# Both sequences' score matmuls in one group, masked products behind the projection, projection units over four PSUM banks

## The chip, the cores and the metric

One core of a Trainium2 chip runs the kernel alone. The metric is device time in microseconds (us) of one execution. The kernel before has a median of 1904.95 us over 3 runs (1902.01 to 1908.65). The trace comes from one more execution, of 1907.42 us, whose span on the engines is 1905.6 us.

## The reference

The input x is 32 sequences of 512 tokens with 256 channels. Each token is normalised; the result goes through a state space layer (Mamba) and, beside it, through one of eight experts chosen per token; both are added to x.

```python
xn = _layernorm(x, axis=-1)
xz = jnp.einsum('bld,ed->ble', xn, W_in)             # 1024 columns: x_in and z, 512 each
x_in, z = jnp.split(xz, 2, axis=-1)
xc = silu(conv4(x_in) + conv_b)                      # causal, per channel, 4 taps
ssm = jnp.einsum('bld,ed->ble', xc, W_x)             # B and C (64 states each) and dt
h = A_bar * h + x_t[:, :, None] * (B_t[:, None, :] * dtb)   # along the sequence
y_t = jnp.einsum('bds,bs->bd', h, C_t)
y = (y + xc * D) * silu(z)
out = x + jnp.einsum('bld,od->blo', y, W_out) + expert[argmax(xn @ gate_w + gate_b)](xn)
```

The kernel computes the recurrence over 128 tokens at once as a masked matrix of scores (C of one token against B of another, with the decay between them) times x, and joins the four blocks of a sequence by cross products.

## The kernel before, in words

The 32 sequences are taken as 16 pairs. A step of number n does the first half of the work for pair m = n + 1 (called ab in the code's flags: projection, convolution, token products, exponents, routing) and the second half for pair n (cd: scores, products, gates, output projection). So there are 17 steps: the first, n = -1, has only the first half; n = 0 to 14 are mixed; the last, n = 15, has only the second half. Behind them the tokens, scattered by expert to DRAM, are read back in tiles of 128 and multiplied with the expert's weights; the change leaves that part alone.

Every engine has its own instruction list, written out by hand in a function `step`, and waits for the others by counted semaphores; so the order of the calls in `step` is the order of the work on that engine. PSUM has eight banks of 512 columns, in four pairs: proj, stage, level and yout. Each pair is a ring of two: a new use waits until the use two before has been read.

What a mixed step does around the change:

- **Turned inputs.** TensorE (PE) turns the normalised tokens (`turn_x`) into proj banks; ScalarE (ACT) rounds them to the high part and VectorE (DVE) computes the low part (`low_part`, line 767).
- **Units.** The projection has 16 units (`project` on PE, line 398): sequence ab of the pair, 128 channels c, and isz, which says whether it belongs to x or z. A unit is six matmuls of 512 columns. `UNITS` gives their order. A z unit is read by ACT alone (silu, line 623). An x unit is read by ACT for the first tap and the bias (line 626) and then by DVE for three more taps (`conv`, line 777); only then is its bank free. Two units later ACT applies the silu (`silu_x`, line 633).
- **Scores.** `score` (line 471) computes for one sequence and one of seven levels four blocks of 128 x 64 scores from the factors `fac`. The states of the first sequence lie in partitions 0 to 63 of `fac`, those of the second in 64 to 127, so each matmul uses one half of the array's rows. `mask_level` on DVE (line 809) copies the scores that the level's mask selects into the matrix `gm`, which `clear_gm` (line 794) has set to a diagonal before.
- **Cross products.** `cross` (lines 481 to 485) computes the blocks between different 128-token blocks in two stage banks per sequence; `cross_copy` on ACT (lines 608, 653, 654) copies them into `gm`.
- **Products.** `product_y` (line 494) multiplies `gm` with the turned x (`xct`) for one sequence and 128 channels, into a yout bank. DVE adds and gates (`gate_y`, lines 821 and 824), ACT takes the high part (`gated_high`, line 646), DVE the low part (`gated_low`, line 830), and `product_out` (line 510) projects to the output, again into yout banks, from where DVE adds to the residual (line 837).

On PE the order of a mixed step is: turned inputs; for u = 0 to 6 the score of sequence 0 at level u and unit u, then unit 7; the cross products; for u = 0 to 7 unit 8 + u, the score of sequence 1 at level u (but for u = 7), and after every second unit a product of sequence 0. Then follow the second sequence's turned x, the logits, its products, the token products, exponents and output projections.

```python
for u in range(8):
    if do_cd and u < LEVELS:
        score(n, 0, u)
    if do_ab:
        project(m, u)
```

Of the kernel before, what the change touches and what calls it, by code (L numbers as in the profile page):

```python
# [7 lines left out]
P = 128  # L8
# [10 lines left out]
L = 512  # L19
# [19 lines left out]
LEV = 2 * LEVELS  # L39
# [7 lines left out]
UNITS = [(0, 0, 0), (0, 0, 1), (0, 1, 1), (0, 1, 0), (0, 2, 0), (0, 2, 1), (0, 3, 1), (0, 3, 0),  # L47
         (1, 0, 0), (1, 0, 1), (1, 1, 1), (1, 1, 0), (1, 2, 0), (1, 2, 1), (1, 3, 0), (1, 3, 1)]
# [72 lines left out]
def mamba_moe(nc, x, w_in, w_x, w_out, conv, a_row, gate_w, gate_b, ew, eb, smap, mask, ident_d, upper_d,  # L121
# [13 lines left out]
    with ExitStack() as ctx:  # L135
# [74 lines left out]
        proj_bank, stage_bank, level_bank, yout_bank = (banks(n) for n in ("proj", "stage", "level", "yout"))  # L210
# [142 lines left out]
        def _(pe):  # L353
# [9 lines left out]
            def proj_begin(m, k):  # L363

                at, w = (k - 2, m) if k >= 2 else (k - 2 + PROJ, m.plus(-1))
                u = at - TURNS
                if u >= 0 and UNITS[u][2]:
                    after(pe, z_done, w.count(2 * CD, OF_KIND[u]))
                else:
                    after(pe, proj_done, w.count(DONE, TURNS + OF_KIND[u] if u >= 0 else at + 1))  # L370
                return proj_bank[k % 2]

            stage = Use(stage_bank, stage_full, stage_copied)
            level = Use(level_bank, level_full, level_done)
            yout = Use(yout_bank, yout_full, yout_done)

            def turn_x(m, ab, k):
# [4 lines left out]
                ps = proj_begin(m, u)  # L382
# [4 lines left out]
            def project(m, u):  # L387
# [5 lines left out]
                ps = proj_begin(m, TURNS + u)  # L393
# [94 lines left out]
            def product_y(n, ab, c):  # L488
                if c == 0:
                    after(pe, level_done, n.count(LEV, (ab + 1) * LEVELS))  # L490
# [24 lines left out]
            def step(n, do_ab, do_cd):  # L515
# [699 lines left out]
```

## Time and profile before

| | |
|---|---|
| median of 3 runs | 1904.95 us |
| profiled execution | 1907.42 us |
| its span on the engines | 1905.6 us |
| PE matmul busy | 1756.2 us, 92% |
| DVE busy | 1224.4 us, 64% |
| ACT busy | 706.1 us, 37% |
| PE L471, scores | 1792 passes, busy 250.9 us |
| DVE L809, masked copies | 224, busy 115.8 us |

A row of the timeline has the start and the length in us, the engine, the line of the kernel, the operation, the tile written and the tiles read, the shape and the count of instructions merged into it; in square brackets follows how long the engine was idle before it, and what ended that. PEld is PE's loading of weights, which has its own rows beside those of the matmuls. A row of groups has busy time in us and the mean of one instruction in ns, then the idle time before them. A matmul of fp32 operands has two rows of each kind, since it is done in two passes; "x8" for `score` is four matmuls. The length of a single PE row includes what the pipeline takes, so the distance between starts tells what a matmul costs.

### The profile page before, as it was taken

Reading aid. Unit: us, or ns where it says so; the run is one execution under the profiler, and the core shown is the slowest. Engines: PE = TensorE matmul, PEld = TensorE weight load, DVE = VectorE, ACT = ScalarE, POOL = GpSimd, SP = SyncE. Lnnn points to the kernel's source line nnn. Section 1 sums busy time; section 2 is a strip of 40 time slices with the busy share of each in tenths; the row PEclk is TensorE's granted clock in tenths of the full one; section 3 lists DMA queues with packets and bytes.
Section 4 is the critical chain, followed back from the end, with each engine's and each line's share of the span. In section 5 each row is a group of like instructions: output and inputs, shape, how many; then the busy total and the mean of one; then the engine's idle time right before and its main releaser. Section 6 shows DMA issues by size and latency. Waiting matters only on the chain. (4 is left out here: it accounts for less than half of the span.)

```text
span 1905.6 us, 31979 instructions
## 1 busy us (share of the span) xinstructions
PE 1756.2 (92%) x9744; PEld 1392.2 (73%) x9745; DVE 1224.4 (64%) x2930; ACT 706.1 (37%) x1419; POOL 482.3 (25%) x483
## 2 busy tenths in 40 slices
PE   5799999999999999999999999999999997977877
PEld 4677777777877787778777877777777876766655
DVE  4767676666767676767666767666676757454544
ACT  3434444433444343434434344434344432122221
POOL 1111303030303030302121120303030304355565
PEclk9899999999999999999999999999999997988888
DMA  4010202020202011110102020202020102477775
GB/s 129 6 39 1 89 1 89 1 91 1 89 1 91 1 51 39 43 49 28 62 19 73 4 86 2 90 1 89 1 89 1 68 0 87 144 229 229 222 226 172
DMA packets 97503, 130.22 MB, mean 68 GB/s; under 512 B 12796, under 2 KB 83967, under 8 KB 97216
## 3 DMA queue, kind: packets, MB, share of 16 engines
q1 hardware_dynamic: 77664, 75.43, 13.2%
q0 software_dynamic: 19680, 52.79, 7.7%
q8 instruction: 85, 1.39, 0.3%
q14 instruction: 74, 0.61, 0.1%
HBM read 75.41 MB, written 53.81 MB: 68 GB/s over the span
## 5 line engine op out<-in xcount | busy, mean ns | idle before, releaser
L777 DVE SCALAR_TENSOR_TENSOR xc<-proj,convs,xc 128x511 f32<-128x511 f32 (+2 forms) x384 | 287.1, 748 | 178.9 <-ACT xc L626 165.8
L494 PE MATMUL yout<-gm,xct 128*128 128x512 f32 (+3 forms) x1024 | 298.5, 440 | 0.7 <-issue 0.7
L471 PEld LDWEIGHTS level<-fac 64*128 64x128 f32 x1792 | 221.1, 192 | 84.7 <-issue 82.2
L494 PEld LDWEIGHTS yout<-gm,xct 128*128 128x128 f32 x1024 | 184.8, 191 | 109.7 <-issue 63.4
L471 PE MATMUL level<-fac 64*128 64x64 f32 x1792 | 250.9, 282 | 10.4 <-DVE gm L809 10.4
L398 PE MATMUL proj<-xt_hi,win_hi 128*128 128x512 f32 x512 | 227.2, 444 | 8.4 <-DVE xc L777 7.6
L1114 POOL DMA_INDIRECT xs_dram<-xn,pos x128 | 126.6, 989 | 335.4 <-DVE pos L917 301.3
L398 PE MATMUL proj<-xt_lo,win_hi 128*128 128x512 f32 x512 | 204.5, 399 | 0.0
L398 PE MATMUL proj<-xt_hi,win_lo 128*128 128x512 f32 x512 | 203.9, 398 | 0.0
L626 ACT ACTIVATE xc<-proj,convs 128x512 f32<-128x512 f32 x128 | 99.5, 777 | 238.4 <-PE proj L398 238.4
L821 DVE SCALAR_TENSOR_TENSOR xc<-xc,convs,yout 128x512 f32<-128x512 f32 x128 | 95.5, 746 | 125.1 <-PE yout L494 125.0
L1099 POOL TENSOR_SCALAR var_eps<-mv 128x8 f32<-128x8 f32 x16 | 3.9, 241 | 636.3 <-DVE mv L751 636.3
L809 DVE COPY_PREDICATED gm<-masks,level 128x256 f32<-128x256 uint8 x224 | 115.8, 517 | 74.8 <-PE level L471 69.7
L1169 POOL DMA_INDIRECT out_x<-xc,pos x136 | 135.6, 997 | 101.7 <-DVE pos L1085 64.1
L623 ACT ACTIVATE gz<-proj 128x512 f32<-128x512 f32 x128 | 76.4, 597 | 217.5 <-PE proj L398 217.4
L510 PE MATMUL yout<-wout_hi,gy_hi 128*128 128x256 f32 x512 | 147.5, 288 | 1.3 <-DVE res L837 1.0
L510 PE MATMUL yout<-wout_hi,gy_lo 128*128 128x256 f32 x512 | 145.7, 285 | 0.0
L510 PE MATMUL yout<-wout_lo,gy_hi 128*128 128x256 f32 x512 | 145.4, 284 | 0.0
L1114 POOL DMA_INDIRECT rs_dram<-res,pos x128 | 123.0, 961 | 61.2 <-issue 37.8
L398 PEld LDWEIGHTS proj<-xt_hi,win_hi 128*128 128x128 f32 x512 | 97.2, 190 | 39.1 <-DVE xc L777 10.6
L738 ACT ACTIVATE xc<-proj 128x256 f32<-128x256 f32 x136 | 50.7, 383 | 193.1 <-PE proj L583 192.3
L412 PE MATMUL stage<-wx,xc 128*128 128x129 f32 x1024 | 117.1, 274 | 0.4 <-ACT lgt L608 0.4
(167 smaller groups left out, 3178.5 us busy)
## 6 DMA issues: line engine op xcount, KB each, us to landing
xn<-xs_dram SPq DMA_DIRECT2D x136, 128.5 KB, 3.0
xc<-rs_dram SPq DMA_DIRECT2D x136, 128.0 KB, 3.2
xn<-in_x SPq DMA_DIRECT2D x16, 1024.0 KB, 7.9
res<-in_x SPq DMA_DIRECT2D x16, 1024.0 KB, 5.7
out_x<-xc,pos POOLq DMA_INDIRECT x136, 3.7
xs_dram<-xn,pos POOLq DMA_INDIRECT x128, 2.6
rs_dram<-res,pos POOLq DMA_INDIRECT x128, 2.4
xc<-in_ew SPq DMA_DIRECT2D x1, 2048.0 KB, 19.0
```

Of the source, the lines that this page charges most:

```text
L398: ins = pe.matmul(ps[:, :], wi[:, k, w], xi[:, k, ab, :], start=(n == 0), stop=(n == 3 * KD - 1))
L412: ins = pe.matmul(ps[:, s * w:(s + 1) * w], blk(xc[m.par], ab, j)[:, c, :], wx[:, c, :], start=(c == 0), stop=(c == CD - 1))
L471: ins = pe.matmul(ps[:, j * P // 2:(j + 1) * P // 2], kq, right, start=True, stop=True)
L494: ins = pe.matmul(ps[:, j * P:L], xct[:, j, c * P:(c + 1) * P], gm[:, ab, j * L:(j + 1) * L - j * P], start=(j == 0), stop=(j == KB - 1))
L510: ins = pe.matmul(ps[:, s * DM:(s + 1) * DM], g[:, c, :], w[:, c, :], start=(k == 0), stop=(k == 3 * CD - 1))
L623: act.activation(gz[m.par][:, c, ab, :], proj_bank[u % 2][:, :], ACT.Silu).then_inc(z_done, 1)
L626: act.activation(xc[m.par][:, c, ab, :], proj_bank[u % 2][:, :], ACT.Identity, scale=convs[:, c, DC - 1:DC], bias=convs[:, c, DC:DC + 1]). ...
L777: ins = dve.scalar_tensor_tensor(out_c[:, s:L], proj_bank[u % 2][:, 0:L - s], convs[:, c, DC - 1 - s:DC - s], out_c[:, s:L], ALU.mult, ALU ...
L809: dve.copy_predicated(right, masks[:, l * w:(l + 1) * w].rearrange("p (g h) -> p g h", h=h).unsqueeze(1) .to_broadcast([P, KB, g, h]), lev ...
L821: dve.scalar_tensor_tensor(y, y, convs[:, c, DC + 1:DC + 2], yout_bank[u % 2][:, :], ALU.mult, ALU.add).then_inc(yout_done, 1)
L1114: pool.indirect_dma_start(dst, bass.IndirectOffsetOnAxis(ap=pos[pair.par][:, q:q + 1], axis=0), rows_sb[:, q, :], None).then_inc(sent, 16)
L1169: pool.indirect_dma_start(out[:, :], bass.IndirectOffsetOnAxis(ap=tok_i[r], axis=0), rs_t[r], None, bounds_check=T - 1, oob_is_err=False). ...
```

## The change

The level banks become one tensor of two banks, one bank per sequence. `scores(n, l)` replaces `score(n, ab, l)`: for each of four blocks it issues the matmul of sequence 0 and then that of sequence 1, each into its own bank, 16 passes in all; it waits for the masked copy of the level before. `mask_level` copies both banks in one instruction of 512 columns. `UNITS` becomes the plain order, x and z in turn. A unit no longer uses the two proj banks but one of four, the two yout banks and the two proj banks in rotation (`unit_bank`). All 16 units come in one run with a group of scores behind every even unit up to unit 12; the cross products and all four products of sequence 0 come behind them. On ACT `cross_copy` and `gated_high` come behind the last unit and the last silu; on DVE both clearings of `gm` come before the third low part, and the gates of sequence 0 behind the last convolution.

```diff
-LEV = 2 * LEVELS
+LEV = LEVELS
+SLOT = 2
-UNITS = [(0, 0, 0), (0, 0, 1), (0, 1, 1), (0, 1, 0), (0, 2, 0), (0, 2, 1), (0, 3, 1), (0, 3, 0),
-         (1, 0, 0), (1, 0, 1), (1, 1, 1), (1, 1, 0), (1, 2, 0), (1, 2, 1), (1, 3, 0), (1, 3, 1)]
+UNITS = [(ab, c, z) for ab in range(2) for c in range(CD) for z in range(2)]
...
-        proj_bank, stage_bank, level_bank, yout_bank = (banks(n) for n in ("proj", "stage", "level", "yout"))
+        proj_bank, stage_bank, yout_bank = (banks(n) for n in ("proj", "stage", "yout"))
+        unit_bank = yout_bank + proj_bank
+        level_two = ctx.enter_context(nc.psum_tensor("level", [P, 2, 512], F32))
+        level_bank = [level_two[:, ab, :] for ab in range(2)]
...
-                ps = proj_begin(m, TURNS + u)
+                if u >= 4:
+                    unit_done(m, u - 4)
+                elif u >= 2:
+                    after(pe, proj_done, m.count(DONE, u + 1))
+                else:
+                    after(pe, yout_done, m.plus(-2).count(YOUT, YOUT - 1 + u))
+                ps = unit_bank[u % 4]
...
-            def score(n, ab, l):
+            def scores(n, l):
 
                 after(pe, kq_ready, n.count(LEVELS, l + 1))
-                ps = level.begin(n, LEV, ab * LEVELS + l)
+                after(pe, level_done, n.count(LEV, l))
                 for j in range(KB):
-                    kq = fac[ab * DS:(ab + 1) * DS, l, j * P:(j + 1) * P]
-                    right = kq.rearrange("p (g t h) -> p g t h", t=2, h=1 << l)[:, :, 1, :]
-                    ins = pe.matmul(ps[:, j * P // 2:(j + 1) * P // 2], kq, right, start=True, stop=True)
+                    for ab in range(2):
+                        kq = fac[ab * DS:(ab + 1) * DS, l, j * P:(j + 1) * P]
+                        right = kq.rearrange("p (g t h) -> p g t h", t=2, h=1 << l)[:, :, 1, :]
+                        ins = pe.matmul(level_bank[ab][:, j * P:j * P + P // 2], kq, right, start=True, stop=True)
                 ins.then_inc(level_full, 1)
...
-                for u in range(8):
-                    if do_cd and u < LEVELS:
-                        score(n, 0, u)
+                for u in range(16):
                     if do_ab:
                         project(m, u)
+                    if do_cd and u % SLOT == 0 and u // SLOT < LEVELS:
+                        scores(n, u // SLOT)
                 if do_cd:
                     cross(n, 0), cross(n, 1)
-                for u in range(8):
-                    if do_ab:
-                        project(m, 8 + u)
-                    if do_cd and u < LEVELS:
-                        score(n, 1, u)
-                    if do_cd and u % 2:
-                        product_y(n, 0, u // 2)
+                    for c in range(CD):
+                        product_y(n, 0, c, do_ab)
...
-                    units(m, range(8))
-                if do_cd:
-                    cross_copy(n, 0), cross_copy(n, 1)
+                    units(m, range(16))
...
+                if do_cd:
+                    cross_copy(n, 0), cross_copy(n, 1)
+                    for c in range(CD - 1):
+                        gated_high(n, 0, c)
...
-                                    .to_broadcast([P, KB, g, h]),
-                                    level_bank[u % 2][:, 0:KB * w].rearrange("p (j g h) -> p j g h", j=KB, h=h)
-                                    ).then_inc(level_done, 1)
+                                    .to_broadcast([P, 2 * KB, g, h]),
+                                    level_two[:, :, :].rearrange("p a (j r) -> p (a j) r", j=KB)[:, :, 0:w]
+                                    .rearrange("p k (g h) -> p k g h", h=h)).then_inc(level_done, 1)
...
-                for u in range(8):
-                    if do_cd and u < LEVELS:
-                        mask_level(n, 0, u)
+                for u in range(16):
+                    if do_cd and u % SLOT == 1 and u // SLOT < LEVELS:
+                        mask_level(n, u // SLOT)
                     if do_ab:
                         project(m, u)
```

Three places where instructions move. Register instructions and equal rows that follow are left out.

PE, from a score to the products of a mixed step; `level` is a score's bank, `proj` and `yout` are the banks of units and products. Before:

```order
L471 MATMUL level<-fac 128x64 x4
L494 MATMUL yout<-gm,xct 128x512
L494 MATMUL yout<-gm,xct 128x384
L494 MATMUL yout<-gm,xct 128x256
L494 MATMUL yout<-gm,xct 128x128
L398 MATMUL proj<-xt_hi,win_hi 128x512
L398 MATMUL proj<-xt_lo,win_hi 128x512
L398 MATMUL proj<-xt_hi,win_lo 128x512
```

The same engine with the change, from the last group of scores on:

```order
L481 MATMUL level<-fac 128x64 x8
L407 MATMUL yout<-xt_hi,win_hi 128x512
L407 MATMUL yout<-xt_lo,win_hi 128x512
L407 MATMUL yout<-xt_hi,win_lo 128x512
L407 MATMUL proj<-xt_hi,win_hi 128x512
L407 MATMUL proj<-xt_lo,win_hi 128x512
L407 MATMUL proj<-xt_hi,win_lo 128x512
L491 MATMUL stage<-fac 128x128
L492 MATMUL stage<-kx,fac 128x256
L494 MATMUL stage<-kx,fac 128x256
L495 MATMUL stage<-fac 128x128
L506 MATMUL yout<-gm,xct 128x512
```

A group now holds eight matmuls, units write yout banks as well, and no product stands between units any more.

DVE, from the clearing of `gm` on, at the start of a mixed step (L777 and L778 are the convolution, L809 and L810 the masked copy). Before:

```order
L794 TENSOR_SCALAR gm<-ident,diag 128x128 x4
L767 TENSOR_TENSOR xt_lo<-proj,xt_hi 128x512
L809 COPY_PREDICATED gm<-masks,level 128x4x64
L777 SCALAR_TENSOR_TENSOR xc<-proj,convs,xc 128x511
L777 SCALAR_TENSOR_TENSOR xc<-proj,convs,xc 128x510
L777 SCALAR_TENSOR_TENSOR xc<-proj,convs,xc 128x509
L809 COPY_PREDICATED gm<-masks,level 128x4x32x2
L809 COPY_PREDICATED gm<-masks,level 128x4x16x4
L809 COPY_PREDICATED gm<-masks,level 128x4x8x8
```

With the change:

```order
L796 TENSOR_SCALAR gm<-ident,diag 128x128 x4
L768 TENSOR_TENSOR xt_lo<-proj,xt_hi 128x512
L778 SCALAR_TENSOR_TENSOR xc<-yout,convs,xc 128x511
L778 SCALAR_TENSOR_TENSOR xc<-yout,convs,xc 128x510
L778 SCALAR_TENSOR_TENSOR xc<-yout,convs,xc 128x509
L810 COPY_PREDICATED gm<-masks,level 128x8x64
L778 SCALAR_TENSOR_TENSOR xc<-proj,convs,xc 128x511
L810 COPY_PREDICATED gm<-masks,level 128x8x32x2
```

Each masked copy has eight blocks for four and stands behind a convolution; convolutions read yout and proj banks in turn.

ACT, around the copies of the cross products (L608, L653 and L654 before; L623 is the silu of z, L626 the first tap, L633 the silu of x). Before:

```order
L633 ACTIVATE xc<-xc 128x512
L626 ACTIVATE xc<-proj,convs 128x512
L608 ACTIVATE gm<-stage 128x384
L653 ACTIVATE gm<-stage 128x256
L654 ACTIVATE gm<-stage 128x128
L623 ACTIVATE gz<-proj 128x512
```

With the change, where L640 is the silu of x, L630 that of z, L615, L660 and L661 are the copies and L653 is the high part of a gate:

```order
L640 ACTIVATE xc<-xc 128x512
L630 ACTIVATE gz<-proj 128x512
L615 ACTIVATE gm<-stage 128x384
L660 ACTIVATE gm<-stage 128x256
L661 ACTIVATE gm<-stage 128x128
L653 ACTIVATE gy_hi_50<-gz 128x512
```

The copies stood in the middle of the units, behind the tap of unit 7; now they stand behind the silu of the last x unit.

## Rows read from the trace of the kernel before

**Rows 1.** Page, part 1: busy us of each engine, share of the span

```profile
PE 1756.2 (92%) x9744; PEld 1392.2 (73%) x9745; DVE 1224.4 (64%) x2930; ACT 706.1 (37%) x1419; POOL 482.3 (25%) x483
```

**Rows 2.** Stretch of a mixed step: length, busy us PE, PEld, DVE, ACT, POOL, clock

```profile
891.00:992.00 101.00, 96.75 (x563) 76.55 (x561) 69.24 (x156) 40.57 (x80) 20.60 (x21) 1.00 0.13 43
```

**Rows 3.** Timeline of PE in a mixed step

```profile
899.81 0.39 PE L398 MATMUL proj<-xt_hi,win_lo 128*128 128x512 f32 x1
...
900.51 0.39 PE L398 MATMUL proj<-xt_hi,win_lo 128*128 128x512 f32 x1
900.83 1.10 PE L471 MATMUL level<-fac 64*128 64x64 f32 x8
...
903.46 1.10 PE L471 MATMUL level<-fac 64*128 64x64 f32 x8
```

**Rows 4.** Timeline of PE in the last step

```profile
1592.60 2.00 PE L471 MATMUL level<-fac 64*128 64x64 f32 x16
1605.00 8.76 PE L471 MATMUL level<-fac 64*128 64x64 f32 x40 [10.40 <-DVE gm L809]
1613.56 0.74 PE L481 MATMUL stage<-fac 64*128 64x128 f32 x2
...
1618.51 3.51 PE L471 MATMUL level<-fac 64*128 64x64 f32 x16
...
1635.70 2.42 PE L494 MATMUL yout<-gm,xct 128*128 128x512 f32 x8
1637.96 1.04 PE L461 MATMUL stage<-ident,xc 128*128 128x128 f32 x8
```

**Rows 5.** Timeline of PE, the logits that are turned

```profile
968.75 1.95 PE L435 MATMUL stage<-ident,lgt 8*128 8x8 f32 x16
```

**Rows 6.** Timeline of DVE and ACT at the start of a mixed step

```profile
895.86 1.29 DVE L767 TENSOR_TENSOR xt_lo<-proj,xt_hi 128x512 fp32r<-128x512 f32 x2 [1.23 <-ACT xt_hi L615]
...
897.07 0.72 DVE L809 COPY_PREDICATED gm<-masks,level 128x256 f32<-128x256 uint8 x1
...
898.31 0.78 ACT L626 ACTIVATE xc<-proj,convs 128x512 f32<-128x512 f32 x1 [1.99 <-PE proj L398]
...
899.12 2.31 DVE L777 SCALAR_TENSOR_TENSOR xc<-proj,convs,xc 128x511 f32<-128x511 f32 x3 [1.33 <-ACT xc L626]
```

**Rows 7.** Timeline at the cross products

```profile
915.36 0.49 PE L481 MATMUL stage<-fac 64*128 64x128 f32 x2
...
916.32 0.49 ACT L608 ACTIVATE gm<-stage 128x384 f32<-128x384 f32 x1
...
916.86 0.29 PEld L481 LDWEIGHTS stage<-fac 64*128 64x128 f32 x2
```

**Rows 8.** Groups of DVE and ACT: busy us, mean ns of one, idle before

```profile
L809 DVE COPY_PREDICATED gm<-masks,level 128x256 f32<-128x256 uint8 x224 | 115.8, 517 | 74.8 <-PE level L471 69.7 <-DVE gm L809 0.5
...
L633 ACT ACTIVATE xc<-xc 128x512 f32<-128x512 f32 x128 | 79.7, 623 | 1.2 <-DVE xc L777 1.2
...
L767 DVE TENSOR_TENSOR xt_lo<-proj,xt_hi 128x512 fp32r<-128x512 f32 x64 | 41.3, 685 | 24.8 <-ACT xt_hi L615 24.8
...
L794 DVE TENSOR_SCALAR gm<-ident,diag 128x128 f32<-128x128 f32 x128 | 28.0, 287 | 0.0
```

**Rows 9.** Groups of DVE for a product

```profile
L824 DVE TENSOR_TENSOR gz<-gz,xc 128x512 f32<-128x512 f32 x128 | 97.0, 758 | 4.4
...
L821 DVE SCALAR_TENSOR_TENSOR xc<-xc,convs,yout 128x512 f32<-128x512 f32 x128 | 95.5, 746 | 125.1 <-PE yout L494 125.0
...
L830 DVE TENSOR_TENSOR gy_lo<-gz,gy_hi 128x512 fp32r<-128x512 f32 x128 | 86.0, 681 | 0.0
```

**Rows 10.** Stretches behind the turned states of two steps

```profile
871.30:878.10 6.80, 6.12 (x25) 5.26 (x24) 6.53 (x15) 3.15 (x7) 0.89 (x1) 0.50 0.00 0
972.50:979.30 6.80, 5.42 (x37) 4.64 (x37) 6.56 (x17) 3.32 (x9) 0.09 (x1) 1.00 0.00 1
```

**Rows 11.** Groups of PE in the first step

```profile
L398 PE MATMUL proj<-xt_hi,win_hi 128*128 128x512 f32 x32 | 15.2, 476 | 8.2 <-DVE xc L777 7.6 <-DVE xt_lo L767 0.7
```

More of the change, by code:

```diff
@@ L361, in begin, with unit_done @@
                     return self.banks[(pair.off * per + k) % 2]
[L363 to L368, printed above, removed]
-                else:
-                    after(pe, proj_done, w.count(DONE, TURNS + OF_KIND[u] if u >= 0 else at + 1))
-                return proj_bank[k % 2]
+            def unit_done(m, u):
+                if UNITS[u][2]:
+                    after(pe, z_done, m.count(2 * CD, OF_KIND[u]))
+                else:
+                    after(pe, proj_done, m.count(DONE, TURNS + OF_KIND[u]))
             stage = Use(stage_bank, stage_full, stage_copied)
-            level = Use(level_bank, level_full, level_done)
             yout = Use(yout_bank, yout_full, yout_done)
@@ L381, in turn_x @@
                     after(pe, xn_ready, m.count(1, 1))
-                ps = proj_begin(m, u)
+                if u < 2:
+                    unit_done(m.plus(-1), 4 * CD - 2 + u)
+                else:
+                    after(pe, proj_done, m.count(DONE, u - 1))
+                ps = proj_bank[u % 2]
                 for j in range(KB):
@@ L486, in cross, with product_y @@
                           stop=True).then_inc(stage_full, 1)
-            def product_y(n, ab, c):
+            def product_y(n, ab, c, with_ab=False):
+                if with_ab and ab == 0 and c < 2:
+                    unit_done(n.plus(1), 4 * CD - 4 + c)
                 if c == 0:
-                    after(pe, level_done, n.count(LEV, (ab + 1) * LEVELS))
+                    after(pe, level_done, n.count(LEV, LEVELS))
                     after(pe, stage_copied, n.count(STAGE, (C_TRB if ab else C_XB)  + (KB if ab else 0)))
@@ L622, in unit @@
                 if isz:
[L623 removed]
+                    act.activation(gz[m.par][:, c, ab, :], unit_bank[u % 4][:, :], ACT.Silu).then_inc(z_done, 1)
                 else:
[L626 removed]
+                    act.activation(xc[m.par][:, c, ab, :], unit_bank[u % 4][:, :], ACT.Identity,
                                    scale=convs[:, c, DC - 1:DC], bias=convs[:, c, DC:DC + 1]).then_inc(tap_ready, 1)
@@ L665, in step @@
                     high_part(m, 2), high_part(m, 3)
-                    units(m, range(8))
-                if do_cd:
-                    cross_copy(n, 0), cross_copy(n, 1)
-                if do_ab:
-                    units(m, range(8, 11))
-                for c in range(CD):
-                    if do_cd and c < CD - 1:
-                        gated_high(n, 0, c)
-                    if do_ab:
-                        units(m, range(11 + 2 * c, min(13 + 2 * c, 16)))
-                if do_ab:
+                    units(m, range(16))
                     for v in range(2 * CD):
@@ L796, in clear_gm, with mask_level @@
                 ins.then_inc(gm_cleared, 1)
-            def mask_level(n, ab, l):
-                u = ab * LEVELS + l
-                after(dve, level_full, n.count(LEV, u + 1))
+            def mask_level(n, l):
+                after(dve, level_full, n.count(LEV, l + 1))
                 if l:
-                    after(dve, level_done, n.count(LEV, u))
+                    after(dve, level_done, n.count(LEV, l))
                 else:
-                    after(dve, gm_cleared, n.count(2, ab + 1))
+                    after(dve, gm_cleared, n.count(2, 2))
                 dve.wait_ge(large_ready, 1)
@@ L956, in step @@
                 if do_cd:
-                    clear_gm(n, 1)
-                for u in range(8):
-                    if do_ab:
-                        project(m, 8 + u)
-                    if do_cd and u < LEVELS:
-                        mask_level(n, 1, u)
-                    if do_cd and u % 2:
-                        gate_y(n, 0, u // 2)
-                        if u > 1:
-                            gated_low(n, 0, u // 2 - 1)
+                    for c in range(CD):
+                        gate_y(n, 0, c)
+                        if c:
+                            gated_low(n, 0, c - 1)
                 if do_ln:
```

10 lines of the change are left out of this document (5 added, 5 removed).

## The prediction

> **What bounds the kernel now.** Read the busy shares first: TensorE (PE) is busy for 92% of the span, VectorE (DVE) for 64%, ScalarE (ACT) for 37% [rows 1]. The expert tiles behind the last step are left alone. So the stretch to read is the mixed step, of which there are 15 (n = 0 to 14), about 100 us each; in the one shown PE is busy for 96.75 of 101 us, at a granted clock of 1.00, which is 2.4 GHz [rows 2]. The timeline of PE inside one shows no gaps: a score of one sequence and one level, a unit of the projection, the next score, and so on [rows 3]. Its two prices come from there. Within a unit the matmuls from 899.81 to 900.51 start 0.70 us apart with two others between them, 0.233 us each, so six take 1.40 us. From score to score is 903.46 - 900.83 = 2.63 us. A score therefore costs PE 2.63 - 1.40 = 1.23 us, and there are 14 in a step.
>
> What is in these 1.23 us? Eight passes (four matmuls, each in two passes). In the last step two scores stand together and 16 passes take 2.00 us, against 1.10 for eight [rows 3, 4]: 0.90 for eight more, 0.1125 us a pass. The other 0.33 us is entering and leaving, paid once per score. A pass loads 128 columns of weights and then streams 64 columns. The small matmuls that turn the logits stream 8 columns instead of 64, and 16 of their passes take 1.95 us, as long as 16 passes of scores [rows 4, 5]. So it is the weight load that sets the pass, and the stream lies behind it. At the lower clock the same pass costs 8.76 / 40 = 0.22 us [rows 4]: the load goes with the clock, it is not the issue of instructions.
>
> **The change part by part.** *Scores.* One group of 16 passes replaces two of eight: seven groups in a step for 14. The loads of the two sequences go to different halves of the array (rows 0 to 63 and 64 to 127) and their results to different banks. No row shows two loads to different halves next to each other without a wait: the only such place, between the two cross products, starts 0.05 us after ACT's copy ended [rows 7]. So the price of the group has to be bounded. Lower end: the two halves load at the same time, 8 x 0.1125 + 0.33 = 1.23 us. Upper end without a new cost: loads one after the other, 16 x 0.1125 + 0.33 = 2.13 us. I take the lower end, because the load is the only thing that sets a pass and the two halves share neither the rows of the array, nor the partitions they read, nor a bank. That saves 7 x 1.23 = 8.6 us a step.
>
> The Trainium skill (TensorE: Matmul & The Clock Gate, Part 3, on what overlaps) says that a weight load runs beside a matmul in flight only when their row groups differ. The rows disagree for loads of the same group, since the 8-column and the 64-column passes cost the same [rows 4, 5]; by that rule the pair would gain what a stream now costs, but by the rows no stream is left to hide, and the sum would stay at the upper end, 1893 us for 1805, which is the first rival. The Trainium skill (TensorEngine Tiling (Array Packing), Tiling Modes, Key Properties) says that different tiles can run weight loads and matmuls in parallel; whether that covers two loads no run here shows, and if it does the sum is mine.
>
> *Scores wait for masks.* A level now takes both banks, so the scores of level l wait for the masked copy of level l-1, and DVE does that copy behind a convolution. The chain from the end of the unit with the convolution: ACT's first tap 0.78, three convolution steps 2.31, the copy, and some 0.15 for the hops [rows 6]. The copy has 512 columns for 256. DVE takes 0.287 us for 128 columns and 0.685 for 512, about 0.27 per 256 more. The copy takes 0.517 in the mean of the seven levels, 0.72 in the two finest, so 0.43 in the other five [rows 6, 8]; these become 0.70, and the fine ones something between 0.99 and twice 0.72; I take 1.3, since their price goes with the short runs they write. The chain is then 4.55 us for the first two levels and 3.95 for the others. PE has 1.23 + 2 x 1.40 = 4.03 us of work in that time. It waits some 0.6 us once (a late start delays the next chain too, so the second fine level adds nothing), and the other five levels are a tie, for which I put 0.1 us each. Cost 1.1 us a step; bounds 0 and 2.
>
> *Products and cross products behind the projection.* ACT copies the cross products only behind the last unit, and behind the silu that waits for the last convolution. From the end of unit 14: tap 0.78, convolution 2.31, silu 0.62, first copy 0.49, hops 0.2, in all 4.4 us. PE meanwhile has unit 15 (1.40), 0.1 for entering and the first cross product (1.50) [rows 6 to 8]. The second cross product needs the bank that this copy frees, so PE waits 1.4 us that it does not wait now. The four products cost 2.26 us each (1635.70 to 1637.96, with the step to the next work [rows 4]), now back to back with two banks: DVE needs 0.75 + 0.76 for the gate and 0.68 for the low part, 2.19 [rows 9], a tie; bounds 0 and 0.5 a step, taken as 0.
>
> *Hidden.* The second clearing of gm (four instructions of 0.29 us [rows 8]) now comes before the third low part, where DVE waits 1.23 us for ACT today [rows 6]; uncovered it would cost 1.1. Units 0 and 1 use the products' banks and so wait for the last two residuals, but in DVE's order these stand before the low parts that unit 0 needs anyway. One copy per level for two takes some 0.16 us a level off DVE, which is not the bound here.
>
> Per mixed step: 8.6 - 1.1 - 1.4 = 6.1 us, times 15 = 92 us.
>
> *First step.* It has no scores. PE waits there 7.6 us for convolutions [rows 11], because a unit needs the bank of the unit two before; with four banks it has two units more (2.8 us) of room. I take all of it, 8 us with the restarts; bounds 0 and 10.
>
> *Last step.* It has no units, and one level's scores must wait for the copy of the level before. From 1605.00, when DVE's first copy is done, to 1637.96 it takes 33 us now [rows 4]. After: the first copy 0.6 later; six rounds of eight passes' time at the lower clock (1.75), entering (0.5) and the copy with hops (0.8), 18.3; cross products 4.95 as now; four products 9.0. Sum 33: no change, bounds 3 either way.
>
> Sum: 92 + 8 = 100 us off the profiled execution's 1907.4, that is 1807; the median of the runs shown lies 2.5 us below that execution: **1805 us**.
>
> **The rivals.**
> 1. *The loads stay one after the other.* For it: in before every load waits for the one ahead, a fixed 0.11 us. Against: all of those go to the same half. The groups then save only the entering, 7 x 0.33 = 2.3 us a step; a slot of 4.93 us covers the copies, the 1.4 us at the cross products stays: 0.9 x 15 = 14. First step 8 off, last step 10 more (six rounds with 16 passes at the lower clock, 1.7 us longer each). 11 off: 1893 us.
> 2. *Each change of half costs as much as a change between unit and score* (slower). A matmul of two passes for one sequence, then one for the other: seven changes in a group, at half of 0.33 us. Group 2.13 + 1.16 = 3.29 us for 2.46 now, so 5.8 us a step more, and 1.4: 108 us, with the first step off and some 17 on the last, about 2022 us. It decides from 0.02 us per change on: 784 changes in the program eat the 11 us of rival 1 and 6 more at 0.022. For it: entering does cost 0.17. Against: that is a change of the array's shape, which the two halves share. The Trainium skill (TensorEngine Tiling (Array Packing), Key Properties) says that a change of the tiling mode drains the engine and a change of the tile alone does not; by that this rival falls, and the 0.33 us agrees with its first half.
> 3. *The clock falls once more in each step.* Today PE's clock stands at 0.50, 1.2 GHz, for 6.8 us behind the turned logits and states of one step, and at 1.00 in the same stretch of the next [rows 10]. If the 1.4 us wait between cross products of 64 rows does the same, half of 6.8 us is lost 15 times, 51 us: 1856. Against: in the second of these stretches PE is idle for 1.4 of 6.8 us too, and the clock holds.
> 4. *The change does not do what it says*: the loads overlap, but DVE's copies cost twice what they do now, 1.44 us for every level. The chain is then 4.7 us against 4.03, and PE waits 0.65 us in every second slot, 1.5 us a step more than in my sum: 1828. DVE itself, with 2.5 us for a convolution beside the copy, becomes the limit from 1.5 us per copy on; at 2.5 us nothing would be left.
>
> **How the numbers follow.** Mine 0.53, between 1785 (no wait in the slots) and 1845 (loads that overlap by half: group 1.68, 4.0 us a step). Rivals 3 and 4 together 0.11, at 1856 and 1828. Rival 1 0.21: with the first step and entering it is faster by 0.6%, but terms of both signs are small there, so I give 0.14 of it to faster, 0.06 to no change and 0.01 to slower. Rival 2 0.15, of which 0.02 is no change. Three runs spread by 0.35%, so 0.3% (5.7 us) is about what can be told from no change. Faster 0.78, within 0.3% 0.08, slower 0.14. The range leaves out rival 2 and the far ends: 1783 to 1900.
>
> **What would show it.** Right: a slot of two units and one group near 4.1 us on PE, with 16 passes within some 1.3 us; idle of about 1.4 us before the second cross product, put down to ACT; a mean copy near 0.87 us; no wait of PE for convolutions in the first step; steps of some 94 us. Wrong: 16 passes in 2 us (rival 1) or 3 (rival 2); PE waiting for DVE's copy in every slot (rival 4); new entries at the lower clock behind the cross products (rival 3).

## The result and the profile after

The changed kernel takes **1816.71 us** (median of 5 runs, 1807.39 to 1821.42) against 1904.95 before: a ratio of **0.953** (95% interval 0.951 to 0.955). The forecast was 1805 in a range of 1783 to 1900.

First the page of the changed kernel, part 1 and three groups of part 5 (the masked copy is line 810 now, the scores are line 481):

```profile
PE 1625.6 (90%) x9744; PEld 1293.8 (72%) x9745; DVE 1209.3 (67%) x2818; ACT 709.8 (39%) x1419; POOL 483.6 (27%) x483
...
L481 PEld LDWEIGHTS level<-fac 64*128 64x128 f32 x1792 | 114.4, 194 | 67.8 <-issue 67.8
...
L481 PE MATMUL level<-fac 64*128 64x64 f32 x1792 | 129.4, 285 | 27.6 <-DVE gm L810 27.6
...
L810 DVE COPY_PREDICATED gm<-masks,level 128x512 f32<-128x512 uint8 x112 | 98.5, 879 | 14.0 <-PE level L481 13.8
```

PE is busy for 131 us less than before, with the same 9744 matmuls [rows 1]. Where that comes from shows in the timeline of PE in one mixed step (start, length, line, count, idle before it and what ended it; the units of the projection are left out):

```profile
836.45 1.11 PE L481 MATMUL level<-fac 64*128 64x64 f32 x16
841.04 1.11 PE L481 MATMUL level<-fac 64*128 64x64 f32 x16 [0.48 <-DVE gm L810]
845.10 1.11 PE L481 MATMUL level<-fac 64*128 64x64 f32 x16
...
861.24 1.11 PE L481 MATMUL level<-fac 64*128 64x64 f32 x16
866.67 0.48 PE L491 MATMUL stage<-fac 64*128 64x128 f32 x2
...
869.60 0.49 PE L491 MATMUL stage<-fac 64*128 64x128 f32 x2 [1.36 <-ACT gm L615]
...
871.10 10.58 PE L506 MATMUL yout<-gm,xct 128*128 128x512 f32 x32
881.52 1.04 PE L470 MATMUL stage<-ident,xc 128*128 128x128 f32 x8
```

Sixteen passes take 1.11 us, as long as eight did [rows 3]. In the window of the weight loads inside one group (length, busy us, loads, granted clock, DMA share, GB/s) eight loads start within 0.44 us, in pairs that start 0.007 us apart, 0.11 us from pair to pair:

```profile
853.16:853.60 0.44, 0.43 (x8) 1.00 0.83 298
```

So two loads run at the same time; whether it is the two halves of the array that allow it is tested below. The groups stand 4.03 to 4.06 us apart, which is two units and 1.23 us. There is one wait for a masked copy, in front of the second group, and one of 1.36 us for ACT in front of the second cross product.

The windows of the four parts of the program (length, busy us of PE, PEld, DVE, ACT, POOL, granted clock, DMA share, GB/s), before: the first step; 14 mixed steps; the last mixed step and the last step; the expert tiles:

```profile
15.30:86.30 71.00, 55.15 (x238) 41.35 (x238) 40.55 (x92) 30.57 (x58) 8.54 (x7) 0.90 0.08 24
86.30:1491.60 1405.30, 1360.34 (x7812) 1079.40 (x7812) 958.63 (x2166) 569.42 (x1120) 276.99 (x272) 0.99 0.13 42
1491.60:1660.70 169.10, 154.87 (x881) 125.07 (x879) 102.26 (x229) 51.97 (x102) 55.84 (x58) 0.92 0.25 80
1660.70:1905.60 244.90, 185.80 (x818) 146.35 (x816) 115.66 (x413) 50.71 (x136) 138.25 (x139) 0.87 0.69 212
```

and after:

```profile
15.20:72.60 57.40, 49.74 (x239) 39.54 (x239) 40.91 (x92) 30.61 (x58) 8.56 (x7) 0.94 0.09 29
72.60:1400.50 1327.90, 1256.41 (x7811) 1001.54 (x7812) 945.48 (x2068) 572.43 (x1120) 277.28 (x272) 0.98 0.13 44
1400.50:1564.00 163.50, 139.39 (x881) 111.69 (x879) 100.49 (x215) 52.15 (x102) 56.03 (x58) 0.90 0.26 83
1564.00:1805.50 241.50, 180.02 (x818) 141.04 (x816) 115.14 (x413) 51.15 (x136) 139.16 (x139) 0.88 0.71 215
```

The first step lost 13.6 us, the 14 mixed steps 77.4, the stretch with the last step 5.6, the tiles, which the change doesn't touch, 3.4. That is 100 us between the two profiled executions. The one of after, 1807.39, is the fastest of its five runs: its mean granted clock is 0.955, the others have 0.945 to 0.950. So the mixed steps have to be looked at by their clock. Five stretches like these stand behind the cross products of five of the 15 steps (window, busy PE, granted clock):

```profile
393.90:400.70 6.80, 6.80 (x16) 0.50 0.00 0
588.40:591.80 3.40, 3.40 (x6) 0.52 0.00 0
871.70:875.10 3.40, 3.40 (x9) 0.52 0.00 0
967.30:974.10 6.80, 6.80 (x15) 0.51 0.00 0
1158.40:1165.20 6.80, 6.80 (x16) 0.51 0.00 0
```

Each begins 0.3 to 2.3 us behind the end of the wait of 1.36 us, and PE is busy through all of it, with matmuls that take twice their time. Before, the clock fell in mixed steps almost only at the exponents, in five of them [rows 10].

### The profile page after: what moved, and what is told of

Its sections match the earlier page's. It is cut to its first block and busy times, and to the rows that moved or that the text cites. A ratio compares the mean times of both kernels' runs of the same rounds, so it can differ in the third digit from the quotient of the medians.

```text
span 1805.5 us, 31537 instructions
## 1 busy us (share of the span) xinstructions
PE 1625.6 (90%) x9744; PEld 1293.8 (72%) x9745; DVE 1209.3 (67%) x2818; ACT 709.8 (39%) x1419; POOL 483.6 (27%) x483
## 3 DMA queue, kind: packets, MB, share of 16 engines
q8 instruction: 83, 1.36, 0.3%
## 5 line engine op out<-in xcount | busy, mean ns | idle before, releaser
L778 DVE SCALAR_TENSOR_TENSOR xc<-yout,convs,xc 128x511 f32<-128x511 f32 (+2 forms) x192 | 143.7, 749 | 66.2 <-ACT xc L633 61.6
L778 DVE SCALAR_TENSOR_TENSOR xc<-proj,convs,xc 128x511 f32<-128x511 f32 (+2 forms) x192 | 143.8, 749 | 61.8 <-ACT xc L633 57.2
L481 PEld LDWEIGHTS level<-fac 64*128 64x128 f32 x1792 | 114.4, 194 | 67.8 <-issue 67.8
L481 PE MATMUL level<-fac 64*128 64x64 f32 x1792 | 129.4, 285 | 27.6 <-DVE gm L810 27.6
L653 ACT ACTIVATE gy_hi<-gz 128x512 fp32r<-128x512 f32 x128 | 78.5, 624 | 162.9 <-DVE gz L825 162.9
L421 PEld LDWEIGHTS stage<-wx,xc 128*128 128x128 f32 x1024 | 115.6, 191 | 0.8 <-issue 0.8
L615 ACT ACTIVATE fac<-stage 128x384 f32<-128x384 f32 x192 | 85.8, 487 | 67.5 <-PE stage L456 66.0
L407 PE MATMUL yout<-xt_hi,win_hi 128*128 128x512 f32 x256 | 109.8, 429 | 0.0
L810 DVE COPY_PREDICATED gm<-masks,level 128x512 f32<-128x512 uint8 x112 | 98.5, 879 | 14.0 <-PE level L481 13.8
L407 PE MATMUL proj<-xt_hi,win_hi 128*128 128x512 f32 x256 | 106.5, 416 | 0.0
```

Source lines behind the costliest of these rows:

```text
L407: ins = pe.matmul(ps[:, :], wi[:, k, w], xi[:, k, ab, :], start=(n == 0), stop=(n == 3 * KD - 1))
L421: ins = pe.matmul(ps[:, s * w:(s + 1) * w], blk(xc[m.par], ab, j)[:, c, :], wx[:, c, :], start=(c == 0), stop=(c == CD - 1))
L481: ins = pe.matmul(level_bank[ab][:, j * P:j * P + P // 2], kq, right, start=True, stop=True)
L615: act.activation(out_ap, in_ap, fn, **kw).then_inc(stage_copied, 1)
L778: ins = dve.scalar_tensor_tensor(out_c[:, s:L], unit_bank[u % 4][:, 0:L - s], convs[:, c, DC - 1 - s:DC - s], out_c[:, s:L], ALU.mult, ALU ...
L810: dve.copy_predicated(right, masks[:, l * w:(l + 1) * w].rearrange("p (g h) -> p g h", h=h).unsqueeze(1) .to_broadcast([P, 2 * KB, g, h]), ...
```

## The experiments

All are compared with the kernel before, run beside them, which stayed within 0.03% of its 1904.95. The table is for reading along. "Cross" counts the mixed steps of 15 in which the granted clock stands at 0.50 behind the cross products; the step is the mean of 14 in the profiled execution.

| kernel | median us | ratio, 95% interval | group us | step us | cross |
|---|---|---|---|---|---|
| the change | 1816.7 | 0.951 to 0.955 | 1.11 | 94.9 | 5 |
| sequences apart | 1865.4 | 0.975 to 0.981 | 1.60 | 98.5 | 9 |
| one half only | 1929.4 | 1.011 to 1.015 | 2.00 | 102.0 | 14 |
| two by two | 1837.1 (one run) | | 1.16 | 96.8 | 14 |
| first step on two banks | 1832.8 | 0.960 to 0.965 | 1.11 | 95.2 | 7 |
| cross copies first | 1781.8 | 0.935 to 0.938 | 1.11 | 92.9 | 0 |
| pairing alone | 1796.4 | 0.942 to 0.945 | 1.11 | 93.6 | 0 |
| + exponents in four banks | 1767.8 | 0.928 to 0.930 | 1.11 | 92.3 | 0 |
| + two pairs in the last step | 1762.0 | 0.924 to 0.927 | 1.11 | 92.3 | 0 |
| + residual first | 1754.0 | 0.919 to 0.922 | 1.11 | 91.8 | 0 |

**What makes sixteen passes as short as eight: one half only.**

```diff
-                        kq = fac[ab * DS:(ab + 1) * DS, l, j * P:(j + 1) * P]
+                        kq = fac[0:DS, l, j * P:(j + 1) * P]
```

> The changed kernel, but the scores of both sequences read the factors of the first sequence (partitions 0 to 63) and still go alternately to the two banks; the scores of the second sequence are left out of the result. Theory (it is the two halves that load together): 16 passes in about 2.0 us, 1885 to 1915 us as with the sequences one after the other. Rival (the alternating banks are what lets the passes overlap, not the halves): 16 passes in 1.1 us, 1817 within 6 us.

The timeline of PE, one group of it:

```profile
395.71 2.00 PE L481 MATMUL level<-fac 64*128 64x64 f32 x16
```

The weight loads in it, as above:

```profile
395.70:396.25 0.55, 0.54 (x5) 1.00 0.36 127
```

2.00 us, with the banks still alternating, and five loads in 0.55 us for eight in 0.44. It is the halves, not the banks. (The half of the array and the partitions that a load reads change together here, so these two are not told apart.) The time, 1929 us, lies above the range. Each step is 7.2 us longer than with both halves (102.0 for 94.9), of which the groups explain 7 x 0.89 = 6.2; 14 steps instead of 5 show the fallen clock behind the cross products.

**Must the two loads be neighbours? Sequences apart, and two by two.**

```diff
-                for j in range(KB):
-                    for ab in range(2):
+                for ab in range(2):
+                    for j in range(KB):
```

> The changed kernel, but within a group of 16 passes the four matmuls of sequence 0 come first, then the four of sequence 1, so that neighbouring loads go to the same half of the array except at one place in the middle. Theory (the halves load at the same time only when their loads are neighbours in the program): the 16 passes take about 2.0 us for 1.11, a slot 4.9 us for 4.03. 0.9 x 7 x 15 = 94 us longer, less the 15 us in which the scores of mixed steps wait for masks today, and 6 to 10 us on the last step: 1885 to 1915 us, about 1900. Rival (putting the 16 passes together is enough, or a queue of loads is reordered): 16 passes in 1.1 us, 1817 within 6 us.

Both theories missed: the group takes 1.60 us, between them. The windows of the weight loads inside one group tell why (loads in the column PEld; one that straddles a border counts in both):

```profile
289.75:290.25 0.50, 0.50 (x5) 1.00 0.00 0
290.25:290.56 0.31, 0.31 (x8) 1.00 0.88 317
290.56:291.09 0.53, 0.53 (x8) 1.00 0.17 62
```

Five loads start alone in the first 0.50 us, 0.11 apart. The sixth record starts at 290.254, only 0.06 behind the fifth, and from there two rows of loads run side by side, each at its 0.11 us, until the first is through. I read the second row as sequence 1 (the records don't say which half they load). With 0.49 us more in 7 groups of 15 steps, 51 us, the time of 1865 us is explained. So, by this reading, sequence 1 begins when sequence 0 has four passes behind it and the fifth in hand: a load for the free half goes ahead, but from a short distance. The next kernel tests that distance with the order two matmuls of one sequence, two of the other:

```diff
-                for j in range(KB):
-                    for ab in range(2):
+                for j, ab in ((0, 0), (1, 0), (0, 1), (1, 1), (2, 0), (3, 0), (2, 1), (3, 1)):
+                    if True:
```

> The changed kernel, but within a group two matmuls (four passes) of sequence 0, then two of sequence 1, and so on. With the sequences wholly apart a group took 1.60 us: the first load of the second sequence started 0.50 us after the first load, when the fifth of the first sequence's eight passes loaded. Theory (the queue hands out passes about four ahead of the one that loads, and a load starts when the other half is free): four passes ahead is enough here, 16 passes in 1.11 to 1.25 us, 1817 to 1830. Rival (only loads that are neighbours overlap): three overlaps in a group, 1.7 us, 1865 to 1880.

```profile
281.48 1.16 PE L481 MATMUL level<-fac 64*128 64x64 f32 x16
```

1.16 us: four passes of distance are bridged. The theory holds for the group; the time, 1837 us in one run, is 7 us above its range. In that run the clock stands at 0.50 behind the cross products in 14 steps, and at the exponents in 14 as well, for five and five in the change.

**What the wait at the cross products costs: cross copies first.**

```diff
                     units(m, range(16))
+                if do_cd:
+                    cross_copy(n, 0), cross_copy(n, 1)
+                if do_ab:
                     for v in range(2 * CD):
                         if X_UNIT[v] > 15 - LAG:
                             silu_x(m, v)
                 if do_cd:
-                    cross_copy(n, 0), cross_copy(n, 1)
```

> The changed kernel, but ScalarE copies both cross products before the silu of the last convolution instead of behind it. Theory (the wait of 1.36 us before the second cross product is for that order, and the wait is what lets the clock fall behind it): the wait falls under 0.4 us, 15 x 1.0 to 1.36 = 15 to 20 us; the five stretches at granted clock 0.50 behind the cross products (27 us, half of it lost) go as well, 13 us: 1784 to 1789 us. Rival A (the cross products of 64 rows themselves bring the clock down): the wait goes and the five stretches stay, 1797 to 1802. Rival B (the silu that is now later holds up the token products or the gate): the gain is given back there, 1812 to 1820.

The timeline of PE there, in the profiled execution:

```profile
851.94 0.59 PE L494 MATMUL stage<-kx,fac 64*128 64x256 f32 x2
852.37 0.38 PE L495 MATMUL stage<-fac 64*128 64x128 f32 x2
852.68 0.49 PE L491 MATMUL stage<-fac 64*128 64x128 f32 x2
...
854.24 8.90 PE L506 MATMUL yout<-gm,xct 128*128 128x512 f32 x32
862.98 1.04 PE L470 MATMUL stage<-ident,xc 128*128 128x128 f32 x8
```

No wait, and four products in 8.74 us (854.24 to 862.98) for 10.42 in the step shown above (871.10 to 881.52). The clock fell behind the cross products in none of 15 steps, though the same matmuls of 64 rows stand there: it is the wait. The median falls by 35 us, to 2 us below the theory's range, a step of the profiled execution by 2.0, of which the wait is 1.36. Stretches at 0.50 now stand in 11 steps at the exponents, where the change has five. They cost less than half their length there: the shortest steps of this kernel take 90.9 us without such a stretch and 92.3 with one of 6.8 us, and in the one shown PE is busy for 6.04 of 6.80 us:

```profile
1168.00:1174.80 6.80, 6.04 (x25) 5.52 (x25) 6.56 (x16) 2.51 (x5) 0.14 (x1) 0.50 0.00 0
```

**What the four banks do for the first step: two banks there.**

```diff
-                if u >= 4:
+                if first and u >= 2:
+                    unit_done(m, u - 2)
+                elif u >= 4:
...
-                        project(m, u)
+                        project(m, u, not do_cd)
```

> The changed kernel, but in the first step alone (the one without scores) each unit waits until the unit two before it is through, as with two banks; everywhere else four banks. Theory (the four banks took 8.2 us of waits for convolutions out of the first step, and with them 5 us of matmuls that ran at granted clock 0.50 behind these waits): first step 71 us for 57.3, 1830 us. Rival (only the waits belong to the banks, the clock in the first step has another cause): the units run at 1.00 in spite of the waits, first step 65 to 66 us, 1825 us. A third: nothing of the 13.7 us comes from the banks, 1817.

Two groups of PE in the first step (busy us, mean ns, idle before):

```profile
L409 PE MATMUL yout<-xt_hi,win_hi 128*128 128x512 f32 x16 | 8.4, 524 | 5.6 <-DVE xc L780 5.6
...
L409 PE MATMUL proj<-xt_hi,win_hi 128*128 128x512 f32 x16 | 6.8, 422 | 3.8 <-DVE xc L780 3.8
```

The waits are back, 9.4 us, and so are the slow matmuls: in the change these groups take 6.9 and 6.3 us, with no idle time (both are shown below). The first step is 71.6 us long and the median 16 us higher. The theory holds: the four banks are worth the waits and the low clock behind them.

**The pairing alone.** The order of the kernel before, two projection banks, products between the units, scores of both sequences in groups that alternate between two pairs of banks:

```diff
+                after(pe, level_done, n.count(LEV, max(l - 1, 0)))
...
                 for u in range(8):
                     if do_cd and u < LEVELS:
-                        score(n, 0, u)
+                        scores(n, u)
...
-                    if do_cd and u < LEVELS:
-                        score(n, 1, u)
```

> The pairing of the scores alone: order of units, two projection banks and places of the products and cross products as in the kernel before; only the scores of a level are of both sequences (a group of 16 passes behind no unit or one unit, levels 0 to 6 in the first half of the projection), written alternately to the pair of level banks and to the pair of product banks, with one masked copy for both. Theory (the gain of a mixed step is the pairing's, and the rest of the change only makes room for it): 16 passes in 1.11 us, 6.4 to 8.6 us off a mixed step, no 1.4 us wait at the cross products; the first step stays at 71 us, the last is 8 us shorter: 1770 to 1805 us. Rival (without a slot of two units the scores wait for the masked copies): waits for copies of 0.5 us and more in five of the seven levels, 3 to 5 us a step given back, 1815 to 1850 us.

The waits of PE for a masked copy, for the exponents and in the units (total, times, longest):

```profile
PE stage L449 <- ACT fac L611: 18.1, 45, 1.1
...
PE proj L400 <- DVE xc L780: 13.6, 22, 1.8
PE level L476 <- DVE gm L812: 11.8, 1, 11.8
```

1796 us, 20 us faster than the whole change. With two pairs no score waits in a mixed step (the one wait is in the last step), and there is no wait at the cross products. Against the change, in the profiled executions, the first step is 12 us longer, the 14 mixed steps are 18 shorter together, and the stretch with the last step, where the groups alternate too, is 8 shorter. So the slot of two units and the products behind the projection were not needed for the gain: as the change has them, they cost the wait in every mixed step and the clock behind it in some. It is the wait that costs, not the order: with the cross copies first (1782 us) the moved order is the faster of the two, in the profiled executions by 12 us in the first step and 10 in the 14 mixed steps, less 8 in the stretch with the last step.

**On from there.** The remaining waits were taken one by one, each on top of the one before, beginning with the exponents on top of the cross copies first:

```diff
+        def exp_bank(m, e):
+            return level_bank[e % 2] if e % 4 > 1 else stage_bank[(m.off * STAGE + B_EXP + e) % 2]
...
-                ps = stage.begin(m, STAGE, B_EXP + e)
+                k = B_EXP + e
+                after(pe, stage_copied, m.count(STAGE, k - 3 if e >= 4 else k - 1 if e < 2 else B_EXP - 1))
+                ps = exp_bank(m, e)
```

> The kernel in which ScalarE copies both cross products before the last silu, and in which the twelve exponent tiles of a step also rotate through four banks (the two stage banks and the two level banks, which no score holds at that time) where they had two. Theory (TensorE's 20 us of waits for ScalarE's exponent copies, and the stretches at granted clock 0.50 that stand at 72 to 76 us of eleven steps, both hang on having two banks): the waits fall by 13 to 20 us and most of these stretches go, another 10 to 20 us: 1742 to 1760 us. Rival (VectorE bounds that stretch: TensorE then waits for the gated products instead, and the clock falls at that wait): 1775 to 1785 us, no change against 1782.

```profile
PE yout L527 <- DVE res L845: 26.6, 14, 2.2
```

Neither theory alone: the waits for ACT are gone, but a wait for DVE's residual takes their place, 1.9 us in each of 14 steps. The median is 14 us lower. In the profiled executions 8 of these lie in the 14 mixed steps, 2 in the stretch with the last step and 4 in the tiles, which the edit leaves alone. The windows of the 14 mixed steps, without and with the four banks:

```profile
72.00:1372.30 1300.30, 1251.28 (x7812) 1002.23 (x7813) 947.75 (x2073) 574.00 (x1120) 277.12 (x272) 0.98 0.14 45
71.50:1363.90 1292.40, 1233.50 (x7811) 1000.36 (x7812) 944.90 (x2068) 568.85 (x1120) 276.83 (x272) 0.98 0.13 45
```

PE is busy for 18 us less with the same matmuls and idle for 10 more. So what is gained there goes with the clock: at the exponents it stands at 0.50 for 17 us instead of 65, and for 17 new ones behind the wait for the residual.

```diff
...
-                after(pe, level_done, n.count(LEV, l))
...
+                after(pe, level_done, n.count(LEV, max(l - 1, 0) if last else l))
+                two = pairs[l % 2] if last else level_two
...
```

> The kernel with the exponent tiles in four banks, and in the last step alone the groups of scores go alternately to the level pair and to the product pair, so that a group waits for the copy of the level two before. Theory (in the last step TensorE and VectorE take turns, 1.0 us of wait behind every group): level 1 runs before the long wait, five groups stand behind it for six, without waits between them; from the first masked copy to the cross products 9 to 10 us for 17.5: 7 to 9 us less than the kernel without it. Rival (VectorE's copies bound it): 7 copies of 0.7 to 1.3 us, 6 us, so not they; if the groups run longer than 1.97 us at the lower clock, 3 us less.

```profile
1469.69 1.98 PE L490 MATMUL level<-fac 64*128 64x64 f32 x16 [12.39 <-DVE gm L822]
1471.42 1.95 PE L490 MATMUL yout<-fac 64*128 64x64 f32 x16
...
1478.25 0.74 PE L500 MATMUL stage<-fac 64*128 64x128 f32 x2
```

8.6 us from the first masked copy to the cross products, where 9 to 10 were expected. The stretch with the last step is 9.6 us shorter in the profiled executions; the medians differ by 5.8, where 7 to 9 were expected.

```diff
+                if do_cd:
+                    add_residual(n, 1)
                 if do_ln:
                     ln_apply(l, first=do_ln == "first")
-                if do_cd:
-                    add_residual(n, 1)
```

> The kernel with the cross products copied first, the exponent tiles in four banks and the two pairs of banks in the last step; in addition VectorE adds the second residual of a step ahead of the eight normalising instructions (2.66 us) instead of behind them. Theory (the fourth output product waits 1.7 to 2.2 us for that residual in 14 steps, 26.8 us, because VectorE does the normalising first): the wait goes; VectorE has no idle time in that stretch, so the low parts that the next projection needs come no earlier, and about half is given back there: 0.7 to 1.2 us a step, 1745 to 1753 us. Rival (VectorE bounds the whole stretch): all of it is given back as a wait of the next step's first unit for its low part, 1758 to 1764 us, no change against 1762.

```profile
PE proj L391 <- DVE xt_lo L779: 20.1, 16, 1.8
```

The wait for the residual (26.8 us) is gone and most of it returns as a wait for DVE's low part, 20 us, more than the half that the theory gave back. The median falls by 8, to 1 us above the theory's range and 4 below the rival's. This is the best version, **1754.0 us**, 0.921 of the kernel before. Of what PE still waits for in that stretch, this wait for DVE is the longest.

## Why the prediction was right, and where it was off

- **The group of scores: right, to the hundredth.** 1.23 us with entering and leaving were forecast for 16 passes; the slots of 4.03 to 4.06 us less 2.80 for two units are 1.23 to 1.26. That the load sets the pass and that the halves share nothing carried it, and the one half only shows it. Rivals 1 and 2 fall. Rival 4 falls with the copy in the next point. The Trainium skill (TensorEngine Tiling (Array Packing), Tiling Modes, Key Properties) says that different tiles can run weight loads and matmuls in parallel; the prediction left open whether that covers two loads, and it does here.
- **Waits for masks: 1.1 us forecast, 0.6 measured.** The wait at the fine level came, 0.48 in the step shown; of the 27.6 us in 21 waits, 18.4 are in the last step (six, of which three are shown below), and the other 15, one a step, make 0.61 each. (The prediction's own chain gives 4.55 - 4.03 = 0.52, nearer than the 0.6 that it took.) The five ties at 0.1 cost nothing. The copy was 0.88 in the mean for 0.87, 1.31 at most for 1.3.
- **The cross products: right.** 1.36 for 1.4 us. A step with neither a fallen clock nor the idle time of 1.5 to 2.5 us ("issue") that stands between two steps in five places of both kernels is 92.3 us long where it was 99.0: 6.7, which is 8.6 - 0.6 - 1.36. The forecast was 6.1. The four products behind it ran without a wait, as taken.
- **Rival 3 happened, in part.** It was given a price of 51 us, for all steps. In the profiled execution it struck five steps, 27 us at the lower clock, half of it lost. With the exponents there are 65 us at 0.50 in the 14 mixed steps for 34 before; half of the 31 more is 15 us, so 14 x 6.7 = 93 becomes about the 77 of the windows. The argument against it, that PE idles 1.4 of 6.8 us elsewhere and the clock holds [rows 10], was one row and not enough: the same place falls in other steps. This term, taken as 0 in the sum, is the step that failed, by some 14 us in the profiled execution.
- **The first step: 8 us forecast, 13.6 measured.** The waits were 8.2 us, as read [rows 11]. What was not read is that the matmuls behind them ran at the lower clock: the rows of the projection's 96 matmuls add up to 44.2 us before and 39.2 after. The upper bound of 10 was too low for that. Two of their six groups after, in the first step:

```profile
L407 PE MATMUL yout<-xt_hi,win_hi 128*128 128x512 f32 x16 | 6.9, 432 | 0.0
...
L407 PE MATMUL proj<-xt_hi,win_hi 128*128 128x512 f32 x16 | 6.3, 394 | 0.0
```
- **The last step: 0 forecast, right.** From 1508.61, when the first masked copy is done, to 1541.23 it takes 32.6 us for 33. The timeline of PE after:

```profile
1508.61 1.98 PE L481 MATMUL level<-fac 64*128 64x64 f32 x16 [12.68 <-DVE gm L810]
1512.20 1.97 PE L481 MATMUL level<-fac 64*128 64x64 f32 x16 [1.62 <-DVE gm L810]
1515.20 1.97 PE L481 MATMUL level<-fac 64*128 64x64 f32 x16 [1.03 <-DVE gm L810]
...
1541.23 1.04 PE L470 MATMUL stage<-ident,xc 128*128 128x128 f32 x8
```

So the sum of 100 us, which the profiled execution meets, is met by errors that cancel: 9 too many in the mixed steps and the last, 9 too few in the first step and the tiles (the 3.4 us of the tiles were not followed up). That it fits to the microsecond is luck.

The 11.7 us between 1805 and 1816.7 come from the last line of the sum: it put the median 2.5 us below the profiled execution, as before, and it lies 9.3 above. The four executions that were not profiled have the lower mean clock. In which stretches theirs stood lower is not on record. With the cross copies first the median lies 1 us from the profiled execution (1781.8 and 1780.9), which speaks for the wait at the cross products and does not show it. Which steps are struck stays open: where the wait stands the clock fell in 5, 7, 9, 14 and 14 of 15 steps in five kernels, where it doesn't, in 0 of 15 in five and in the kernel before.

## What to carry to other kernels

When small matmuls cost what their weight load costs, look for two that use different halves of the array and set them next to each other: here the second load was free (16 passes in 1.11 us for eight in 1.10). Then give the engine which must read the result time, by a second pair of banks or by moving other work, and look for the wait that such a move makes on PE: it is paid twice where the clock falls behind it. After each gain read the waits again: here the wait for ACT at the exponents came back as one for DVE's residual, and that as one for its low part.

## What was not expected of the hardware

- By the two orders tried, a load for the free half goes ahead of loads for the busy one from four passes away (group 1.16 us) and not at once from eight (it starts 0.50 us late, 0.06 us behind the fifth of the busy half's loads). The Trainium skill (TensorE: Matmul & The Clock Gate, Part 3, The mechanism) says that a window of 64 pulls such loads ahead; with the sequences apart the ninth load of the group waited for the fifth, so here it was not taken from that far.
- Matmuls of the two halves seem to pass each other: in that kernel the records of the second row of passes begin while three of the first are still to come. The same part says that matmuls start and end in the program's order. No record names its half, so this is a reading, not shown.
- Behind a wait of 1.36 us among 64-row matmuls the clock stood at 0.50 for 3.4 to 6.8 us of busy PE, in 5 to 14 of 15 steps of five kernels; without the wait it did not fall behind the same matmuls in any step.
